# A gated cross-attention and mixture-of-experts block: the copy of the second context half moves by one head in ScalarE's order

**Trace summary.** The page is one execution under the profiler, slowest core; times in us unless marked ns, Lnnn a source line. Parts: engine busy times, 40 slices in busy tenths (PEclk is TensorE's granted clock), DMA queues, the critical chain, the costliest instruction groups (busy, mean ns, idle before and its releaser), DMA issues.

```text
span 659.5 us, 18976 instructions
## 1 busy us (share of the span) xinstructions
PE 582.0 (88%) x6006; PEld 491.7 (75%) x6006; DVE 438.1 (66%) x1190; ACT 428.3 (65%) x1072; POOL 296.0 (45%) x329
## 2 busy tenths in 40 slices
PE   2679999999999999999748995799999999999950
PEld 2348888888888888887527882588888888888840
DVE  6857888888888888888595651246555536455327
ACT  4367888888888888898607741447565656656420
POOL 8303444444444444456620177144477555558110
PEclk9698999999999999999885996799999999999995
DMA  8724667775566565732050042031544643542228
GB/s 227 181 72 120 178 147 191 204 223 142 148 153 148 144 151 155 160 85 50 1 192 2 9 152 97 32 80 47 146 160 112 192 120 104 142 146 64 49 75 307
DMA packets 106776, 84.28 MB, mean 128 GB/s; under 512 B 42915, under 2 KB 100517, under 8 KB 106606
## 3 DMA queue, kind: packets, MB, share of 16 engines
q1 hardware_dynamic: 103694, 75.59, 43.4%
q0 software_dynamic: 3040, 8.16, 3.4%
HBM read 50.45 MB, written 28.30 MB: 119 GB/s over the span
## 4 chain that ended last, share of the span: by engine, by line
PE 80%; DVE 6%; issue 3%; DMA 2%; ACT 1%; SPq 0%; POOL 0%; POOLq 0%; DVEq 0%
PE ps L1137 20%; PE ps L1124 19%; PE ps L981 14%; PE ps L999 7%; PE ps L968 6%; PE ps L898 4%; PE ps L929 4%; PE ps L883 1%; PE ps L1112 1%; DVE x_sb L1499 1%; DVE x_sb L1498 1%; DVE arena L1363 1%; PE ps L1093 1%; PE ps L910 1%; PE ps L956 1%
## 5 line engine op out<-in xcount | busy, mean ns | idle before, releaser
L981 PE MATMUL ps<-ident,probs 112*125 112x112 f32 x768 | 192.8, 277 | 1.8 <-DVE arena L1298 0.7
L763 ACT ACTIVATE probs<-probs,negmax 112x375 f32<-112x375 f32 x256 | 154.4, 607 | 7.1 <-DVE negmax L1286 7.0
L816 ACT ACTIVATE arena<-ps,b 128x256 f32<-128x256 f32 x192 | 79.5, 465 | 119.0 <-PE ps L1124 96.7
L981 PEld LDWEIGHTS ps<-ident,probs 112*125 112x125 f32 x768 | 139.2, 188 | 23.2 <-issue 8.8
L1137 PE MATMUL ps<-w,arena 128*128 128x256 f16 x1152 | 135.9, 277 | 10.6 <-issue 9.0
L1286 DVE CUSTOM_DVE_ANT_0 probs<-ps,neg 112x375 f32<-112x375 f32 x256 | 136.7, 539 | 4.9 <-issue 1.3
L1431 DVE TENSOR_TENSOR arena<-arena 128x512 f16<-128x512 f32 x96 | 75.3, 791 | 95.6 <-ACT arena L821 75.4
L1137 PEld LDWEIGHTS ps<-w,arena 128*128 128x128 f16 x1152 | 113.1, 99 | 29.8 <-issue 15.6
L553 POOL TENSOR_TENSOR probs<-probs,gp_in 112x375 f32<-112x375 f32 x64 | 58.7, 918 | 147.0 <-ACT probs L763 146.6
L1298 DVE TENSOR_TENSOR arena<-ps,gpT 125x336 f32<-125x336 f32 x192 | 97.0, 506 | 35.3 <-PE ps L981 31.8
L1124 PE MATMUL ps<-probs,w 128*128 x816 | 92.1, 273 | 0.5
(11 more groups left out here) (170 smaller groups left out, 778.8 us busy)
## 6 DMA issues: line engine op xcount, KB each, us to landing
kst<-k_scratch SPq DMA_DIRECT2D x64, 140.6 KB, 3.7
w1s<-in_L_ffn_ew_dram SPq DMA_DIRECT2D x8, 1024.0 KB
w2s<-in_L_ffn_ew_dram SPq DMA_DIRECT2D x8, 1024.0 KB, 5.6
x_sent<-y_sb SPq DMA_DIRECT2D x12, 516.0 KB, 5.8
ctx_in<-in_ctx_dram SPq DMA_DIRECT2D x16, 375.0 KB
k_scratch<-kT SPq DMA_DIRECT2D x32, 187.5 KB, 2.5
arena<-y_back SPq DMA_DIRECT2D x7, 512.0 KB, 7.1
k_scratch<-kT SPq DMA_DIRECT2D x32, 93.8 KB, 1.9
```

Of the source, the lines that this page charges most:

```text
L763: act.activation(probs[:, n % PROBS], probs[:, n % PROBS], ACT.Exp, bias=negmax[:, p, n:n + 1], scale=-1.0, accum_out=rowsum[:, p, ORDER[n ...
L816: act.activation(hid32[:, f], ps[:, f // 2 % 4, f % 2 * TILE:(f % 2 + 1) * TILE], ACT.Relu, bias=b1[:, f, e:e + 1]).then_inc(h_relu, 1)
L981: mm = pe.transpose(ps[0:KP, PT[n % 2], c * S:(c + 1) * S], probs[:, n % PROBS, c * KP:(c + 1) * KP], ident[0:S, 0:S])
```

**Starting point.**

| what | value |
|---|---|
| time, median of 3 runs | 662.07 us (661.38 to 665.65) |
| profiled execution: own time, span | 661.38 us, 659.5 us |
| TensorE matmul busy | 582.0 us (88%) |
| VectorE busy | 438.1 us (66%) |
| ScalarE busy | 428.3 us (65%) |
| GpSimd busy | 296.0 us (45%) |
| mean granted TensorE clock | 0.936 of full speed |

**Task.**

```python
q = _split_heads(_layernorm(x) @ wq_k + wq_b, 16)         # x: (16, 112, 256)
k = _split_heads(ctx @ wk_k + wk_b, 16)                   # ctx: (16, 375, 256)
v = _split_heads(ctx @ wv_k + wv_b, 16)
logits = einsum('bhqd,bhkd->bhqk', q, k) / sqrt(16) + (1 - mask) * -1e9
attn = softmax(logits, axis=-1) * group_prob[:, None]     # (16, 16, 112, 375)
out = einsum('bhqk,bhkd->bhqd', attn, v)
x = x + tanh(g_xattn) * (merge_heads(out) @ wo_k + wo_b)
x = x + tanh(g_ffn) * ffn(_layernorm(x))                  # shared MLP and top-2 of 8 experts
```

**Modification.** In ScalarE's step for batch t, the copy of the second context half of batch t + 1 is issued behind the exponential of head LEAD - 3 = 1 where it was behind that of head LEAD - 4 = 0. The first step (t = 0) has no such copy. The copy of GP, behind head 2, stays where it is.

```diff
                     if n == LEAD - 2:
                         prep_piece(t + 1, GP, 1 - p)
-                    if t_next and not first and n == LEAD - 4:
+                    if t_next and not first and n == LEAD - 3:
                         prep_piece(t + 1, CTX1, 1 - p)
                     if t_next and n in PIECES:
                         prep_piece(t + 1, PIECES[n], 1 - p)
```

**Effect.** Change in run time: +1.1%.

| | before | after |
|---|---|---|
| time, median of 9 runs each | 661.71 us (659.94 to 665.65) | 668.03 us (665.66 to 672.37) |
| ratio, 95% interval | 1 | 1.0107 (1.009 to 1.0126) |
| profiled execution: own time, span | 661.38, 659.5 us | 669.29, 667.5 us |
| mean granted TensorE clock | 0.936 | 0.942 |
| first and last start of a score matmul's weight load | 46.6, 316.7 us | 47.0, 324.4 us |

The kernel became slower by 1.1%, some 6 to 7 us. Between the first and the last scores lie 270.1 us before and 277.4 us after, 7.3 us more: the loss is in the attention loop. The granted clock was no lower after.

The account below looks back on a forecast made before the run. The prediction took TensorE to bound the attention part. Stalls of 14 x 0.55 = 7.7 us, less 1.5 us coming back, gave +6.2 us on 662.07, or 668.3 us, range 663.0 to 672.0.

Parts of the forecast that it names:

- The margin: Head 15, keys' first weight load: starts 0.05 us after ScalarE's copy into ctxT ends, so the copy is just in time.
- The slot: ScalarE's queue: exponential 17 goes before the copy, whose start moves 0.59 us later, from 186.15 to 186.74.
- The size of a stall: TensorE at the keys' first load in head 15: some 0.55 us late in each of 14 batches, 7.7 us.
- What comes back: Weight loads of the turns wait 4.3 us for VectorE, which catches up in each stall: 1.5 us taken off.
- The strongest other side: Slack in TensorE's seemingly full time takes up 0.5 us a batch: about 662 us; within 1% had chance 0.51.

**Why the prediction was right, and which of its terms were off.**

The main cause of the measured outcome: ScalarE now finishes its copy of the second context half one exponential later, TensorE reaches the first matmul of the keys some 0.5 us before that copy is done, and stands still there once in each of 14 batches. The trace after shows exactly 14 such waits, 7.0 us of weight-load idle time in all, and none before; the loop from first to last score grew by 7.3 us. The kernel went from 661.71 to 668.03 us.

- *The margin.* The prediction read that before, the copy ended at 186.95 and the keys' weight load began at 187.00, and called the copy just in time with a margin of 0.05 us. Just in time held; the margin was none. After, when TensorE stood waiting, the load again began 0.05 us behind the end of the copy (191.85 to 191.90): this is the hand-over, and the whole place in the queue of 0.59 us became lateness. With the copy one exponential earlier than before, the distance was 0.61 us and the kernel took 661.86 us against 661.50, ratio 1.0002 (0.9979 to 1.0024). Only a later copy costs anything.
- *The slot.* For the extra exponential it took 0.59 us, the spacing of two starts, and not its recorded duration plus the read of its sum that follows (0.607 + 0.196 us). This held, and so did its reading that the exponential's scores are ready early enough for it to go first. After, the exponential starts at 190.47 and the copy at 191.06: 0.59 us. The Trainium skill, page ScalarE: Activation LUTs, section What ACT_TABLE_LOAD costs, says that back-to-back activations overlap by about 93 ns. The trace agrees in kind: the copy of 0.79 us that starts at 191.06 is followed by an exponential at 191.73, an overlap of 0.12 us. With the copy behind one exponential more, the batch grew by 0.59 us again (17.56 to 18.15 us) and the kernel took 675.60 us.
- *The size of a stall.* It gave 0.55 us a batch, 7.7 us in all, though its own times (a load at 187.58 in place of 187.00) make 0.58 us. Measured, the keys' load was 0.59 us late, 0.09 us was made up within the same head, and the batch grew from 17.06 to 17.56 us: 0.50 us, 7.0 us in all. This term was 0.7 us too large. The rest of the 7.3 us of the loop, 0.3 us, fell in one of the first batches (17.13 us before, 17.93 us after).
- *What comes back.* It took off 1.5 us, since weight loads of the turns wait 4.3 us for VectorE over 240 us and VectorE would catch up in each stall. This step failed: the same wait is 4.3 us, 23 times, after the change too. Nothing of it was saved. The traces show why VectorE could not catch up in one of these waits, which comes once a batch at the start of head 5. First before, then after:

```profile
192.30 0.51 DVE L1298 TENSOR_TENSOR arena<-ps,gpT 125x336 f32<-125x336 f32 x1 [0.23 <-PE ps L981]
...
192.86 0.18 PEld L981 LDWEIGHTS ps<-ident,probs 112*125 112x125 f32 x1 [0.20 <-DVE arena L1298]
...
197.12 0.51 DVE L1298 TENSOR_TENSOR arena<-ps,gpT 125x336 f32<-125x336 f32 x1 [0.23 <-PE ps L981]
...
197.68 0.18 PEld L981 LDWEIGHTS ps<-ident,probs 112*125 112x125 f32 x1 [0.20 <-DVE arena L1298]
```

  VectorE's weighing, for which TensorE waits 0.20 us, had itself waited 0.23 us for TensorE's turns. It is a round trip that starts at TensorE, and a stall ahead of it moves both ends alike. The other of the two waits in a batch, 0.17 us, comes right behind the values' weight loads of head 1, before and after; behind those of other heads the same 0.17 us stands where the profile names no engine that was waited for.
- *What was luck.* The two misses partly cancel: 7.0 us shown in the loop against 6.2 us forecast. That the medians then differ by 6.3 us and that 668.03 us lies so near 668.3 is luck, since single executions of the kernel before spread from 659.94 to 665.65 us. Whether the loss would pass 1%, the prediction left about even (0.46, against 0.51 for within 1%); the ratio measured, 1.0107 (1.009 to 1.0126), leaves it nearly there.
- *The strongest other side*, slack hidden in TensorE's full busy time that takes up the stall, did not come: of the 0.59 us by which TensorE's work was late, 0.50 us stayed in the length of the batch. TensorE's own stream set the pace.
- *That it is the wait and not ScalarE's order.* With the keys' first matmuls moved out of head 15, so that nothing there waits for the copy, the late copy gave 666.00 us and the early one 667.16 us, both with 17.41 us a batch. The late copy then shows no cost. That move itself costs 0.35 us a batch, which was not foreseen, and its cause is only partly shown (a new wait for VectorE's mask, 2.0 us in 12 batches).

The Trainium skill, page Perfetto Trace Analysis, section Optimization Strategy, advises to look for the gaps on the most contended engine and for the semaphore that ends them. In the trace before there was no gap to find at this place; what foretold the loss was that the consumer started only 0.05 us after its producer's end.

**What to carry to other kernels.**

Before an instruction of a helping engine is put one place later, look up who consumes its result, and subtract the end of the one from the start of the other in the timeline. Take off the hand-over too, the distance that such a pair has when the consumer did wait (0.05 us here); what is left is the margin. If the consumer runs on the engine that sets the pace, time beyond that margin is paid in every turn of the loop (here 0.50 of the first 0.59 us, and all of the second), and an earlier place paid nothing back. Take the cost of a place in the queue from the spacing of starts. Before you credit recovery from another wait of the pacing engine, look whether the engine it waits for had been waiting for the pacing engine itself; then there is nothing to catch up.

**What the runs showed of the hardware.**

A full busy share of TensorE can hide a loss. With the keys' matmuls grouped behind head 0, the same instructions took 17.41 us a batch where they had taken 17.06. Still TensorE counts as busy nearly all the time there, 239.49 us of 240 against 239.35 us before. From the busy times of that kernel with the copy as early as before:

```profile
60.00:300.00 240.00, 239.49 (x2888) 200.65 (x2886) 202.02 (x659) 206.42 (x605) 105.94 (x135) 1.00 0.63 159
```

The weight loads show it a little better: 200.65 us busy in these 240 us, against 206.73 us before (51.59 + 51.64 + 52.06 + 51.44 over the four windows of 60 us), about two thirds of which is that fewer batches fit into the window (240 / 17.41 = 13.8 against 240 / 17.06 = 14.1). When two schedules of one engine are compared, the length of a batch says more than its busy share.

From the end of one engine's instruction to the start of another engine's that waited for it, these traces show 0.05 us: from ScalarE's copy to TensorE's weight load in the stalls after the change, and from VectorE's weighing (192.30 and 0.51 us, so to 192.81) to TensorE's load at 192.86.
